# A transformer block: head tables built in groups ahead of attention, and one probability remainder moved from GpSimd to VectorE

### What is the reference?

```python
mod = (_silu(L0_c) @ L0_wmod).reshape(L0_c.shape[0], 6, 1, -1)
sa, ca, ga, sb, cb, gb = (mod[:, 0], mod[:, 1], mod[:, 2], mod[:, 3], mod[:, 4], mod[:, 5])
h = _layernorm(x, axis=-1) * (1 + ca) + sa
x = x + ga * attn(h)             # ga, gb clamped away from zero
h = _layernorm(x, axis=-1) * (1 + cb) + sb
x = x + gb * ffn(h)
# attn: c_Q = h @ W_DQ.T; c_KV = h @ W_DKV.T; q_C, q_R from c_Q; k_C, v from c_KV; k_R = rope(h @ W_KR.T)
scores = jnp.clip(jnp.einsum('bhqd,bhkd->bhqk', q, k), -80.0, 80.0)
scores = jnp.where(causal[None, None], scores, -jnp.inf)
weights = jax.nn.softmax(scores / jnp.sqrt(jnp.float32(d_qk)), axis=-1)
out = einsum('bhqk,bhkd->bhqd', weights, v)... @ W_O.T
# ffn: out = xt @ W.T, plus for the top 2 of 8 experts, per (row, col) of mask_idx:
#      xt[:, col] * rw * (softmax(expert_atom_weights) @ atoms * sigmoid(importance))
```

### What does the change do?

Ahead of attention: query/key tables are loaded, built and stored four heads at a time; value/output tables are built in the first batch of attention, two per pair, in the buffer that the projection reads; the row of indices is no longer loaded broadcast to all partitions but spread by TensorE transposes; tokens of the first batch are transposed there, between the other steps. In every pair, `low_prob(pair, 0)` goes from GpSimd's program to VectorE's. Cut to its core:

```diff
 # SyncE, ahead of attention
-            need(sp, "dest", 1)
-            for u in range(2):
-                head_raw(u, u)
...
-            with sp.Fori(0, H // 2 - 1) as m:
-                for u in range(2):
-                    store_head(m * 2 + u, u)
-                    head_raw(m * 2 + (u + 2), u)
+            def raw_heads(g):
+                heads = slice(4 * g, 4 * g + 4)
+                sp.dma_start(rawq[g % 2][:, 0], wuq_t[heads].rearrange("h d l -> d h l")).then_inc(raw_slot[g % 2], 16)
+                sp.dma_start(rawq[g % 2][:, 1], wuk_t[heads].rearrange("h d l -> d h l")).then_inc(raw_slot[g % 2], 16)
+                sp.dma_start(rawq[g % 2][:, 2], wqr[heads].rearrange("h l n -> l h n")).then_inc(raw_slot[g % 2], 16)
+            def store_heads(g):
+                need(sp, "set_hi", 3 * g + 3)
+                need(sp, "set_lo", 3 * g + 3)
+                sp.dma_start(head_w[4 * g:4 * g + 4].rearrange("h p s n -> p h s n"), wstage[:, g % 2].bitcast(F32)).then_inc(set_slot[g % 2], 16)
+            def raw_outs(h):
+                sp.dma_start(rawo[:, h % 3, 0:L], wuv_t[h]).then_inc(wo_slot[h % 3], 16)
+                sp.dma_start(rawo[:, h % 3, L:L + D], wo_t[h]).then_inc(wo_slot[h % 3], 16)
+            mod_part(0)
+            sp.dma_start(xin, x_t[0]).then_inc(s["x_in"], 16)
+            sp.dma_start(wdraw, wd.rearrange("(k p) g n -> p k g n", p=P)).then_inc(s["wd_in"], 16)
...
+            mod_part(1)
+            for g in range(2):
+                need(sp, "modT_mm", g + 1)
+                raw_heads(g)
+            for g in range(2):
+                store_heads(g)
+                raw_heads(g + 2)
+            def store_outs(p):
+                need(sp, "set_hi", 12 + 2 * p + 2)
+                need(sp, "set_lo", 12 + 2 * p + 2)
+                sp.dma_start(head_o[2 * p:2 * p + 2].rearrange("h p s n -> p h s n"), ow[:, p % 2].bitcast(F32)).then_inc(set_slot[p % 2], 16)
+            sp.wait_ge(set_slot[0], 16)
+            pair_weights(0)
+            for g in range(2, 4):
+                store_heads(g)
+                mod_part(g)
+            for g in range(4, 6):
+                need(sp, "modT_mm", g - 1)
+                mod_part(g)
...
 # SyncE, in each pair p of a batch
+                    if first:
+                        for h in range(2 * p + 3, min(2 * p + 5, H)):
+                            need(sp, "set_mm", 4 + h - 2)
+                            raw_outs(h)
+                        store_outs(p)
                     if p == 0:
                         done(sp, "q_mm", 2 * pair + 1)
                         pair_weights(1)
...
 # GpSimd, in each pair
-                    low_prob(pair, 0)
                     sum_front(pair)
 # ScalarE, first batch
+            def high_outs(p, h):
+                need(act, "set_mm", 4 + 2 * p + h + 1)
...
+                copy(ow[:, p % 2, h, 0, :], RP if h else QP, "set_hi")
 # TensorE, ahead of attention
+            def spread(g):
...
+                for n in range(4):
+                    mm = pe.transpose(OP[g % 2][:, n * P:(n + 1) * P], sidf[:, 1, 4 * g + n:4 * g + n + 1].broadcast_to([P, P]), ident)
+            def head_set(g):
+                pe.wait_ge(raw_slot[g % 2], 48 * (g // 2) + 48)
+                if g:
+                    need(pe, "set_lo", 3 * g)
+                for j in range(4):
+                    mm = pe.matmul(SETS[:, j, :], rawq[g % 2][:, 0, j, :], rawq[g % 2][:, 1, j, :], start=True, stop=True)
...
+            spread(3)
+            columns(1)
+            match(2)
+            spread(4)
+            match(3)
+            spread(5)
+            match(4)
+            head_set(0)
+            spread(6)
+            match(5)
+            transpose_tokens(0, 0)
+            transpose_tokens(0, 1)
...
+            for g in range(2, 6):
+                row(g)
+            need(pe, "set_lo", 12)
             need(pe, "wd_lo", 1)
+            def out_table(pair, h):
...
+                pe.matmul(RP if h else QP, rawo[:, head % 3, 0:L], rawo[:, head % 3, L:L + D], start=True, stop=True).then_inc(s["set_mm"], 1)
 # TensorE, in each pair
+                    if first:
+                        out_table(pair, 0)
                     scores(pair, u, 1)
+                    if first:
+                        out_table(pair, 1)
...
+                    if first:
+                        need(pe, "set_lo", 12 + 2 * pair + 1)
                     if follows:
                         rope(ahead, 0)
...
 # VectorE
+            def low_outs(p, h):
+                need(dve, "set_hi", 12 + 2 * p + h + 1)
+                V.tensor_tensor(ow[:, p % 2, h, 1, :], RP if h else QP, ow[:, p % 2, h, 0, :].bitcast(F32), ALU.subtract).then_inc(s["set_lo"], 1)
...
                     if follows:
                         rotate(ahead, 1)
+                    low_prob(pair, 0)
                     if tokens:
                         low_token(b + 1, 0)
                     low_prob(pair, 1)
                     clip(pair, u, 2)
```

More of the change, by code:

```diff
@@ L124, in build @@
         xres, xin, acc = (work[:, n * NT * D:(n + 1) * NT * D].rearrange("p (t n) -> p t n", t=NT) for n in range(3))
-        rows = work[:, NT * D:3 * NT * D].bitcast(I32)
-        rawf = work[:, 2 * NT * D:3 * NT * D].rearrange("p (u n) -> p u n", u=2)
+        rawq = [work[:, n * 2 * NT * D:n * 2 * NT * D + 12 * P].rearrange("p (a h n) -> p a h n", a=3, h=4) for n in range(2)]
+        rawo = work[:, 0:3 * (L + D)].rearrange("p (u n) -> p u n", u=3)
         small = sb("small", [P, PCOLS + 3 * S])
@@ L247, in build @@
         mod_slot = [sem(f"mod_in{n}") for n in range(2)]
-        raw_slot = [sem(f"raw_in{n}") for n in range(2)]
+        raw_slot = [sem(f"rawq_in{n}") for n in range(2)]
         set_slot = [sem(f"set_out{n}") for n in range(2)]
+        wo_slot = [sem(f"rawo_in{n}") for n in range(3)]
         tab_slot = [sem(f"tab_in{n}") for n in range(4)]
@@ L406, in batch @@
                         store_x1(b - 1)
-                    if p > 0 and not (last and p == NPAIR - 1):
+                    if p > 0 and not (last and p == NPAIR - 1) and not (first and p < NPAIR - 1):
                         done(sp, "o_mm", 8 * (pair - 1) + 7)
+                        if first:
+                            for n in range(2):
+                                sp.wait_ge(set_slot[n], 32 + 8 * NPAIR)
                         pair_outs((p + 1) % NPAIR)
@@ L556, in sum_front @@
             def sum_front(pair):
-                need(pool, "e_lo_pool", 3 * pair + 1)
+                done(pool, "e_lo", 3 * pair)
                 done(pool, "e32", NG * pair + 1)
@@ L610, in load_residual @@
             def load_residual(b, first=False):
-                if not first:
+                if first:
+                    need(pool, "set_mm", 4 + H)
+                else:
                     pool.wait_ge(s["h_out"], b * 16)
@@ L645, in batch @@
                         store_tokens(b - 1, True)
-                    if p == 7 and not first:
-                        load_residual(b)
+                    if p == 6 and first:
+                        pool.wait_ge(s["gates_out"], 32)
+                        load_modrow(0)
+                    if p == 7:
+                        load_residual(b, first)
             newton(0)
[L650 to L653, removed]
+            need(pool, "dest", 2)
             batch(0, True, False)
@@ L721, in _, with high_heads @@
             copy(wdr[:, 0], wdraw, "wd_hi")
[L722 to L731, removed]
+            def high_heads(g):
+                act.wait_ge(raw_slot[g % 2], 48 * (g // 2) + 48)
+                if g >= 2:
+                    act.wait_ge(set_slot[g % 2], 16)
+                for m in range(2):
+                    copy(wstage[:, g % 2, 2 * m:2 * m + 2, 2, :].rearrange("p u (h n) -> p u h n", h=2),
+                         rawq[g % 2][:, 2, 2 * m:2 * m + 2, :].rearrange("p h (u n) -> p u h n", u=2), "set_hi")
+                need(act, "set_mm", g + 1)
+                copy(wstage[:, g % 2, :, 0, :], SETS, "set_hi")
+            def high_outs(p, h):
+                need(act, "set_mm", 4 + 2 * p + h + 1)
+                if p >= 2 and h == 0:
+                    act.wait_ge(set_slot[p % 2], 32 + 16 * (p // 2))
+                    done(act, "o_mm", 8 * (p - 2) + 7)
+                copy(ow[:, p % 2, h, 0, :], RP if h else QP, "set_hi")
             def high_query(pair, h, u):
@@ L807, in batch @@
                         high_attn(pair - 1, 1)
-                    if tokens:
+                    if tokens and not first:
                         high_token(b + 1, 0)
                     exps(pair, 1)
+                    if first:
+                        high_outs(p, 1)
+                    if tokens and first:
+                        high_token(b + 1, 0)
                     if tokens:
@@ L828, in batch @@
                     exps(pair, 4)
[L830 to L835, removed]
+            high_heads(0)
+            high_token(0, 0)
```

(155 more changed lines are left out.)

171 lines of the change are left out of this document (59 added, 112 removed).

### Where does the old version spend its time?

One profiled execution on the slowest core, in us unless ns is written; L12 is line 12 of the kernel. 1 busy time (PEld: TensorE's weight loads), 2 busy tenths in 40 slices (PEclk: granted clock), 3 DMA queues, 4 the chain that ended last, 5 costly groups with the idle time before them and its releaser, 6 DMA issues.

```text
span 2182.0 us, 31362 instructions
## 1 busy us (share of the span) xinstructions
PE 1847.7 (85%) x8882; PEld 1510.2 (69%) x8882; DVE 1414.9 (65%) x2549; ACT 982.9 (45%) x1643; POOL 1012.8 (46%) x1124
## 2 busy tenths in 40 slices
PE   5646699999999999989998998999899587999850
PEld 5214588777777777877777787778787576887640
DVE  2423577788677778867767885877775676323545
ACT  0023466455555545555555564556555351333210
POOL 0100455357455736745664674575557321224434
PEclk9856899999999999999999998999999556999985
DMA  4476622232421422232233233223223542457877
GB/s 138 141 259 198 183 88 70 67 107 77 143 78 59 133 99 67 90 130 78 81 110 107 68 107 103 88 78 119 82 77 121 188 159 84 158 166 222 286 253 240
DMA packets 135354, 278.34 MB, mean 128 GB/s; under 512 B 20585, under 2 KB 43753, under 8 KB 134889
## 3 DMA queue, kind: packets, MB, share of 16 engines
q1 hardware_dynamic: 112912, 215.51, 29.5%
q0 software_dynamic: 22240, 60.44, 9.5%
HBM read 209.12 MB, written 66.79 MB: 126 GB/s over the span
## 4 chain that ended last, share of the span: by engine, by line
issue 31%; PE 26%; POOL 25%; DMA 6%; DVE 5%; SPq 3%; ACT 2%; POOLq 2%; DVEq 0%; ACTq 0%
POOL arena L551 6%; PE ps L890 5%; PE ps L892 5%; PE ps L891 5%; POOL turning L547 3%; POOL turning L567 3%; POOL turning L575 2%; PE ps L1186 2%; POOL small L560 1%; DMA work<-pair_d,small 1%; POOL work L600 1%; PE ps L1221 1%; POOL table_d L516 1%; DMA work<-h_d,small 1%; DMA work<-in_wqr 1%
## 5 line engine op out<-in xcount | busy, mean ns | idle before, releaser
L890 PE MATMUL ps<-arena 128*128 128x512 f32 (+1 forms) x1280 | 500.0, 391 | 62.6 <-DVE arena L1335 18.6
L891 PE MATMUL ps<-arena 128*128 128x512 f32 (+1 forms) x1280 | 482.7, 377 | 0.0
L892 PE MATMUL ps<-arena 128*128 128x512 f32 (+1 forms) x1280 | 481.8, 376 | 0.0
L551 POOL TENSOR_TENSOR arena<-small,arena 128x512 fp32r<-128x512 f32 x192 | 258.5, 1346 | 347.7 <-ACT small L748 347.7
L746 ACT ACTIVATE arena<-small 128x512 fp32r<-128x512 f32 x320 | 201.8, 631 | 457.0 <-DVE small L1348 456.2
L890 PEld LDWEIGHTS ps<-arena 128*128 128x128 f32 x1280 | 247.9, 194 | 133.5 <-issue 35.8
L892 PEld LDWEIGHTS ps<-arena 128*128 128x128 f32 x1280 | 247.0, 193 | 44.4
L891 PEld LDWEIGHTS ps<-arena 128*128 128x128 f32 x1280 | 248.2, 194 | 36.7
L1348 DVE SCALAR_TENSOR_TENSOR small<-ps,con 128x512 f32<-128x512 f32 x320 | 218.7, 684 | 81.6 <-PE ps L968 78.3
L711 ACT ACTIVATE arena<-ps 128x512 fp32r<-128x512 f32 (+1 forms) x304 | 173.8, 574 | 168.4 <-PE ps L892 128.1
L968 PE MATMUL ps<-arena 128*128 128x512 f32 (+1 forms) x768 | 214.0, 361 | 0.0
(11 more groups left out here) (235 smaller groups left out, 3506.6 us busy)
## 6 DMA issues: line engine op xcount, KB each, us to landing
arena<-head_o SPq DMA_DIRECT2D x64, 1024.0 KB, 4.9
hw<-head_w SPq DMA_DIRECT2D x64, 512.0 KB, 3.6
pair_d<-small SPq DMA_DIRECT2D x78, 256.0 KB, 2.2
work<-in_x SPq DMA_DIRECT2D x8, 1024.0 KB, 6.3
head_o<-arena SPq DMA_DIRECT2D x16, 512.0 KB, 3.0
work<-in_x POOLq DMA_DIRECT2D x8, 1024.0 KB, 6.3
table_d<-zeros SPq DMA_DIRECT2D x4, 2048.0 KB, 16.4
x_d<-work SPq DMA_DIRECT2D x8, 1024.0 KB, 6.4
```

Of the source, the lines that this page charges most:

```text
L551: pool.tensor_tensor(prob[:, g, 1, :], expo[:, g, :], prob[:, g, 0, :].bitcast(F32), ALU.subtract).then_inc(s["e_lo_pool"], 1)
L890: pe.matmul(o, wgt(0), act_(0), start=first, stop=False, skip_group_check=held)
L891: pe.matmul(o, wgt(1), act_(0), start=False, stop=False, skip_group_check=held)
L892: return pe.matmul(o, wgt(0), act_(1), start=False, stop=last, skip_group_check=held)
```

### How fast was the old version?

| what | value |
|---|---|
| time, median of 3 runs | 2182.13 us (2178.15 to 2183.11) |
| profiled execution: its own time, span | 2183.55 us, 2182.0 us |
| TensorE matmul busy | 1847.7 us (85%) |
| VectorE busy | 1414.9 us (65%) |
| ScalarE busy | 982.9 us (45%) |
| GpSimd busy | 1012.8 us (46%) |
| TensorE clock granted, mean | 0.901 of full |

### What was expected?

Ahead of attention a chain of waits was taken to bound, in attention TensorE. 2182 - 80 (ahead of attention) + 24 (first batch) + 0 (moved remainder) = 2126 us, range 2092 to 2160 us.

### Faster or slower?

Change in run time: -0.59%.

The changed kernel takes 2168.73 us (median of 11 runs, 2155.56 to 2174.96) against 2178.76 us for the kernel before on the same chips: ratio 0.9941, 95% interval 0.9922 to 0.996. It is 0.6% faster; 2126 us, 2.6% faster, had been predicted.

What follows compares the result with a forecast made beforehand.

Steps and rivals of the forecast that it cites:

- the moved remainder: Group 0 remainder, 64 times: GpSimd loses 86 us, VectorE gains up to 74 us; net 0, within -15 and +25 us.
- The step that failed: In attention: VectorE has about 51 us of slack in 200, GpSimd was not the limit, so the move cancels to 0.
- That TensorE bounds a full batch: In attention TensorE bounds: busy 184.70 of 200 us, against VectorE 148.56 and GpSimd 114.48.
- GpSimd's 86 us of work: Group 0 remainder leaving GpSimd: 64 x 1.343 = 86 us, on an engine taken not to be the limit.
- The stage ahead of attention: Head-table loop leaves the path; first down-projection starts near 115 us instead of 195: -80 us.
- The first batch: Gives back together +24 us: value/output tables on TensorE and rope matmuls waiting for tables' copies and remainders.
- The two terms: First batch: sixteen value/output tables, 14 us of TensorE; rope matmul waits of about 1.3 us per pair, some 10 us.
- The way to the other side: VectorE's new step ahead of group 2's clip lengthens each pair by 1.156 us: +74 us, 2200 us; slower 0.05.

### Why was the prediction wrong?

**The main cause is the moved remainder, which was booked as 0 and costs about 30 us.** With the remainder put back on GpSimd and everything else of the change kept, the kernel takes 2136.34 us, ratio 0.978 to the kernel before, where the change as made has 0.9941; the profiled spans are 2137.7 and 2167.4 us. The move alone, on the kernel before, makes that slower: 2204.93 us against 2183.55 us, ratio 1.0107. The layout by itself is therefore a gain of 2.2% (44.3 us of span), near the 2.6% predicted for the whole, and some two thirds of it (29.7 us) went into the move. That the kernel came out faster at all, as forecast, is the layout's doing. On the old layout the move costs less, 17.2 us of span; why it costs more on the new one is not explained.

**The step that failed** was that VectorE's 51 us of idle time in 200 would take the step in and GpSimd, not the limit, would give nothing for it, so that both cancel. The slack was read from a sum of idle time. Most of that idle time is waiting for ScalarE's copies and TensorE's scores: in the kernel before, from 550 to 1500 us, 58.2 and 42.3 us for copies, ahead of two of its steps, and 46.9 us for scores. The moved step does not stand there. It stands in front of the clip of group 2, where VectorE runs without a gap: in pair 5 of one batch the changed kernel has two remainders of 0.68 us back to back, and the clip starts 8.74 us behind that of group 0. With the step back on GpSimd the distance is 8.21 us, with the step moved to the other side of the clip 8.14 us. The exponential that follows waits for that clip; for all clips together ScalarE waits 69.4 us of 220 in the changed kernel. With the group 0 remainder on neither engine a full batch takes 182.5 us; on GpSimd it takes 186.4 us, on VectorE 190.2 us. So the step, with the waits that hang on it, costs 7.7 us a batch on VectorE, nearly 1 us a pair on average, and 3.9 us on GpSimd. The two prices do not cancel: 3.8 us remain in a full batch. Over the span that is 22.9 us in the six full batches, 3.5 in the first and 6.6 behind the start of the last; the stage ahead of attention, where the step does not occur, differs by 3.3 us the other way. Together they make the 29.7 us between the spans.

**That TensorE bounds a full batch** was wrong in the same way. It was busy 184.70 of 200 us before and 181.09 after; were it the bound, VectorE's extra step would have hidden under it. Busy 9 tenths of a stretch, it was still held up by other engines: a later clip on VectorE made the batch longer.

**GpSimd's 86 us of work (64 steps of 1.343 us) were worth less time than that, but not nothing.** On GpSimd the step costs 3.9 us a full batch, 23 us over the six, most of it by holding VectorE up. One VectorE remainder of 0.68 us lasts 2.43 us beside one GpSimd operation (step left out) and 3.64 us beside two in a row (step on GpSimd). The Trainium skill, "SBUF — State Buffer", section "Who interferes with whom", says that a VectorE instruction with two SBUF inputs contends with a GpSimd instruction that reads SBUF; by its section "Summary: rules for kernel authors" the second one to issue is blocked until the first has finished. The trace agrees for the first of GpSimd's operations, which starts 0.06 us ahead of the remainder. It goes beyond the page for the second, which starts 1.49 us behind the remainder and still ends ahead of it. VectorE's clips, which read PSUM and one tile of SBUF, all last 0.67 to 0.70 us. On VectorE the remainder brings a new tie instead: GpSimd's row sum waits for it (52.0 us in 220), and in pair 3 GpSimd's late work falls on three small VectorE steps, which last 0.95, 0.17 and 1.07 us. With those steps moved one slot later they take 0.17 us each, but the kernel won only 3.0 us of span, within the spread of the runs. Pair 3 holds 2.1 of the 3.8 us a batch; the share of this collision in it is open.

**The stage ahead of attention** was right: the first down-projection was put near 115 us and starts at 118.66 us, 195.36 before; -80 us were expected, 74.3 us came by the first mark of attention.

**The first batch** had the right mechanism, its size too small: +24 us expected (14 for sixteen tables on TensorE, 10 for waits on their remainders), +36.6 us measured, of which some 33 belong to the layout (216.9 us with the remainder back on GpSimd, 183.8 before). The two terms themselves measure 16.3 us of TensorE and 5.4 us of waits, 21.7 together. The part left out of the sum is SyncE's queue. The load of pair 1's head weights and the table clears, whose issue holds that queue for some 32 us, had to wait behind the new raw loads and the store. TensorE waits 22.1 us for head weights where it had waited 14.5. With the store put behind the clears and the head weights ahead of the raw loads, the wait is 10.8 us and the first batch takes 210.3 us instead of 220.4, in a single run.

**The way to the other side** put the whole 1.156 us of the new step on the path in each pair, 74 us, and a kernel slower at 2200 us. VectorE's step does stand on the path as feared, at about 0.96 us a pair (7.7 / 8), but the 3.9 us a batch that leave GpSimd come back. The net 29.7 us are less than the layout's 44.3, and so the kernel ended faster.

Added up from the traces, with the layout's parts taken from the kernel that has the remainder back on GpSimd: -71.0 ahead of attention, +33.1 in the first batch, -3.3 in the six full ones, -3.1 behind (all 2137.7 - 2182.0 = -44.3), and +29.7 for the move, which gives -14.6 us, the 2167.4 - 2182.0 of the profiles. The last two small parts of the layout are not explained.

### What carries over to other kernels?

Idle time of an engine is not room for a new step: look at the place in its order where the step would stand, whether a gap is there, and what waits for the next instruction. When work moves between engines, price the step, with its waits, by leaving it out altogether; that gave 7.7 and 3.9 us a batch here, which no busy total showed. Take a change with two parts apart: here two thirds of a gain of 2.2% were hidden by a part that went the other way.

### What did the runs show of the hardware that was not expected?

VectorE's wait for GpSimd is not limited to one instruction: with the remainder back on GpSimd, a VectorE operation of 0.68 us started at 776.60 us and ended at 780.24, behind two GpSimd operations that ran one after the other from 776.54 to 779.68. In the changed kernel even 128x4 steps of VectorE are hit: 0.17 us alone, 0.95 and 1.07 us beside GpSimd's, and both end within 0.05 us of the GpSimd operation beside them.

Moving a step out of the way of a critical one can cost more than it wins: behind the clip, not ahead of it, the same 0.68 us took the kernel to 2197.12 us. GpSimd's fixed order put an addition that ScalarE needs behind a row sum that waits for the step; ScalarE then waits 1.0 us for it in each of 28 pairs.
